# Order of the last softmax and of the first expert block's parts at the border of attention and experts

### Which function is being tuned?

```python
x = L0_attn_x                                    # 4 x 2048 x 256
xn = layernorm(x)
# attention: 16 heads of 64; 4 local (window of 3 buckets), 12 with keys and values sorted by a learned softmax over buckets
dots2 = einsum('buie,buje->buij', bq, concat([bk_sorted, bk])) * 64 ** -0.5
attn2 = softmax(dots2)
attn  = merge_heads(attn2 @ concat([bv_sorted, bv])) @ w_out + b_out
# experts: 64 routed (width 64, top 8 weighted by a softmax router), 2 shared (width 512)
routed = sum_e cw[:, e] * (silu(xn @ W1[e] + B1[e]) @ W2[e] + B2[e])
shared = sum_s silu(xn @ SW1[s] + SB1[s]) @ SW2[s] + SB2[s]
return x + attn + routed + shared
```

### What does the change do?

The steps "max" and "exp" of the last pair's first bank move from behind the last value copies to between the first score bank's copy ("v2", p, 0) and the second score bank ("s", p, 1). The step "g" of the first expert unit moves from behind the second unit's "h" to ahead of it. No step is added or dropped.

```diff
-        s += [("q", p, 1), *first[1], ("op", prev, 3), ("s", p, 0), ("v2", p, 0), ("s", p, 1), ("v2", p, 1), ("v2", p, 2), ("v2", p, 3)]
+        ahead = softmax(p, 0)[:2] if p + 1 == PAIRS else []
+        s += [("q", p, 1), *first[1], ("op", prev, 3), ("s", p, 0), ("v2", p, 0), *ahead, ("s", p, 1), ("v2", p, 1), ("v2", p, 2), ("v2", p, 3)]
...
-    between = {0: [m[0][0], m[0][1], m[1][0], m[1][1], m[0][2], m[0][3], m[1][2], m[1][3]],
+    between = {0: [m[1][0], m[1][1], m[0][2], m[0][3], m[1][2], m[1][3]],
...
+            if n == 1:
+                s.append(("g", *order[0]))
             s.append(("h", k, t))
-            if n > 0:
+            if n > 1:
                 s.append(("g", *order[n - 1]))
```

### What does the profiler show before the change?

How to read it: one execution, slowest core, us unless ns; L and a number is a source line. 1 busy time by engine, 2 the same in 40 slices (tenths; PEclk the granted TensorE clock), 3 DMA queues, 4 the chain that set the end, 5 groups by cost and what they waited for, 6 DMA issues and landing times.

```text
span 483.1 us, 10977 instructions; the slowest of 8 cores (479.9 to 483.1 us)
## 1 busy us (share of the span) xinstructions
PE 468.1 (97%) x3589; PEld 399.6 (83%) x3589; DVE 331.0 (69%) x602; ACT 280.0 (58%) x506; POOL 113.9 (24%) x105
## 2 busy tenths in 40 slices
PE   8899899999999999999999999999999999999994
PEld 8787798988889898898878888888788888888873
DVE  3857778887879868795752425667676677766664
ACT  2657248656686575866776455555555555555542
POOL 4274205004040130301331222222222222222200
PEclk9899999999999999999999999999999999999999
DMA  8943201001010010030120111111111112110003
GB/s 206 303 127 115 79 1 45 2 2 47 2 45 1 2 45 1 3 89 2 26 63 23 31 58 43 45 44 55 55 45 44 45 51 60 44 43 23 1 1 87
DMA packets 12726, 24.28 MB, mean 50 GB/s; under 512 B 1152, under 2 KB 5376, under 8 KB 12544
## 3 DMA queue, kind: packets, MB, share of 16 engines
q1 hardware_dynamic: 12096, 22.42, 15.8%
q10 hardware_dynamic: 576, 1.17, 1.0%
HBM read 20.44 MB, written 1.05 MB: 44 GB/s over the span
## 4 chain that ended last, share of the span: by engine, by line
PE 84%; DVE 7%; issue 3%; ACT 2%; DMA 2%; DVEq 0%; POOL 0%; ACTq 0%; POOLq 0%
PE ps L599 23%; PE ps L601 22%; PE ps L600 22%; PE ps L684 5%; PE ps L762 4%; PE ps L714 3%; PE ps L739 2%; DMA xb<-in_x 2%; PE ps L747 2%; PE ps L729 1%; DVE stats L1043 1%; DVE pr L1133 1%; DVE rmax L1131 1%; PE ps L786 1%; DVE rsum L1142 1%
## 5 line engine op out<-in xcount | busy, mean ns | idle before, releaser
L1003 ACT ACTIVATE slots_l<-ps,consts 128x512 f32<-128x512 f32 x80 | 55.0, 689 | 94.3 <-PE ps L601 93.4
L584 POOL TENSOR_TENSOR mixed_l<-rows_x,mixed_h 128x512 fp32r<-128x512 f32 x40 | 51.8, 1298 | 171.9 <-ACT mixed_h L994 171.9
L1256 DVE TENSOR_TENSOR slots_l<-slots_l 128x512 f32<-128x512 f32 x64 | 44.3, 692 | 55.2 <-ACT slots_l L1003 55.2
L1262 DVE TENSOR_TENSOR wl<-slots_l,wh 128x512 fp32r<-128x512 f32 x80 | 54.9, 686 | 30.5 <-ACT wh L1014 30.5
L599 PE MATMUL ps<-wh,mixed_h 128*128 128x512 f32 x160 | 63.0, 394 | 2.1 <-DVE wl L1262 1.9
L599 PE MATMUL ps<-xh,mixed_h 128*128 128x512 f32 x160 | 62.7, 392 | 0.0
L601 PE MATMUL ps<-wh,mixed_l 128*128 128x512 f32 x160 | 62.6, 391 | 0.0
L600 PE MATMUL ps<-wl,mixed_h 128*128 128x512 f32 x160 | 62.6, 391 | 0.0
L601 PE MATMUL ps<-xh,mixed_l 128*128 128x512 f32 x160 | 62.5, 391 | 0.0
L600 PE MATMUL ps<-xl,mixed_h 128*128 128x512 f32 x160 | 62.3, 389 | 0.0
L579 POOL TENSOR_TENSOR pr<-pr,rinv 128x512 f32<-128x512 f32 x20 | 20.8, 1044 | 150.9 <-DVE rinv L1144 150.9
(11 more groups left out here) (151 smaller groups left out, 946.0 us busy)
## 6 DMA issues: line engine op xcount, KB each, us to landing
rows_x<-in_block_w SPq DMA_DIRECT2D x40, 256.0 KB, 2.6
wst<-in_pair_w SPq DMA_DIRECT2D x8, 512.0 KB, 6.0
rows_x<-slots_l SPq DMA_DIRECT2D x32, 64.0 KB
featw<-in_feat_w SPq DMA_DIRECT2D x1, 1536.0 KB, 18.9
slots_l<-in_x SPq DMA_DIRECT2D x2, 512.0 KB, 13.4
acc<-in_own SPq DMA_DIRECT2D x1, 1024.0 KB, 21.1
out<-acc SPq DMA_DIRECT2D x4, 256.0 KB, 3.0
consts<-in_consts ACTq DMA_DIRECT2D x1, 566.0 KB, 13.3
```

The costliest lines, as they stand in the source:

```text
L584: nc.gpsimd.tensor_tensor(ffn_l[:, k % SLOTS, :], stage[:, k % SLOTS, :], ffn_h[:, k % SLOTS, :].bitcast(F32), ALU.subtract).then_inc(bloc ...
L1003: nc.scalar.activation(hid[:, n % 2, :], psum("h", k, t), ACT.Silu, bias=bias[:, k:k + 1]).then_inc(*free_of(("h", k, t)))
L1256: nc.vector.tensor_tensor(src, src, cwb[:, r % 2, t * FT:(t + 1) * FT], ALU.mult).then_inc(hid_scaled, 1)
L1262: nc.vector.tensor_tensor(gw[:, n % 2, :], hid[:, n % 2, :], gh[:, n % 2, :].bitcast(F32), ALU.subtract).then_inc(g_ready, 1)
```

### What were the times without the change?

| what | value |
|---|---|
| time, median of 3 runs | 486.4 us (485.24 to 486.87) |
| the profiled execution's own time | 484.64 us |
| its span, slowest core | 483.1 us (cores 479.9 to 483.1) |
| TensorE busy | 468.1 us, 97% |
| VectorE, ScalarE, GpSimd busy | 69%, 58%, 24% |
| granted TensorE clock, mean of a core | 0.995 to 1.000 |
| first subtraction of the last pair (L1133) | 243.40 to 244.09 us |

### What was predicted before the run?

TensorE was taken to set the time, with one winnable wait. Exponential 0.5 and exchanged Silu 0.4 gave 0.9 us; 486.4 less 0.9 is 485.5 us, range 484.5 to 486.5.

### Did it help?

About level: a run takes 0.2% less time than it did.

| | before | changed |
|---|---|---|
| median of 17 runs | 486.29 us | 484.95 us |
| ratio to before, 95% interval | | 0.998 (0.9973 to 0.9987) |
| span, slowest core | 483.1 us | 483.1 us |
| range of the cores' spans | 479.9 to 483.1 | 479.4 to 483.1 |
| VectorE, ScalarE, GpSimd busy | 69%, 58%, 24% | 69%, 58%, 24% |

The account below looks back on a forecast made before the run.

Parts of the forecast that it names:

- this hole on TensorE: TensorE's wait between the bias products and the first mixture, 250.68 to 251.50; all but about 0.1 us vanishes, gaining some 0.9.
- TensorE's later work: TensorE's work after the first mixture, without gaps in this stretch, was to start 0.9 us sooner.
- the exchange of the high part with the second Silu: On ScalarE before the first mixture, the high part goes straight behind the first Silu; claimed 0.4 us of the gain.
- the exponential: On ScalarE, the first exponential runs in earlier idle time, so the table load comes sooner; claimed 0.5 us.
- the second Silu, now behind the high part: On ScalarE, it moves to about 250.3 us; nothing on TensorE needs it before 252.
- the way to a slower kernel: On ScalarE, alternating exponential and copy need two more table loads of 1.28 us; time 488.0 us; chance of slower 0.05.

### Why was the prediction right, and by which term it was too high?

The main cause of the measured gain is one wait of TensorE. Before, it stood still for 0.82 us between the bias products and the first product with the experts' second weights, because ScalarE and VectorE delivered the first block's high and low parts too late. With the change they come 0.75 us sooner. From the first bias product to that product it is 1.17 us instead of 1.92, on every core (0.94 is the distance without a wait, so 0.23 us are left), and the whole time fell by 0.2% (ratio 0.998, 0.9973 to 0.9987), 1.0 us of 486.

Point by point:

- That the gain is this hole on TensorE was right. Where the second tile's bias products were put into the hole, with ScalarE's and VectorE's order left alone, the kernel took 485.15 against 486.08 us, as much as was won by the change. That nothing else was won is shown up to the outputs (next point), not behind them.
- That TensorE's later work would move up one to one was right, within the scatter. The mean over the cores of the stretch from the first bias product to the first transposition of the outputs fell from 226.16 to 225.33 us. That is 0.83 us at the far end of 226 us, where 0.75 had been won at the start.
- That the exchange of the high part with the second Silu brings 0.4 us was right. From the start of the first Silu to that of the high part it is 0.78 us instead of 1.16, and with this move alone the gap falls by 0.37 us.
- That the exponential brings 0.5 us was too high; this is the step that was mis-sized. It brought 0.38 us. The prediction let the table load start as soon as the second exponential had ended, at 246.95 us. It started at 247.10 on the same clock, since it waited 0.16 us for the first hidden product: the load stands in ScalarE's queue with the wait of the first Silu ahead of it. So the whole was 0.75 us, where 0.9 had been expected, and of the hole 0.23 us are left from start to start, where about 0.1 had been.
- That the second Silu, now behind the high part, makes nothing late was right. It was put at about 250.3 us; on the clock of the kernel before it ran from 249.71 to 250.38, and the second mixture still follows its bias products at 0.94 us, the distance without a wait.
- That no table loads are added by putting an exponential between two copies was right, so the way to a slower kernel that the prediction named did not come about. The trace has copy, exponential, three copies, exponential with no table load among them; the only idle time is the 0.41 us in which the first exponential waits for its subtraction. The Trainium skill, "ScalarE: Activation LUTs", section "Table sets: the hidden batching unit", says that cheap functions such as copy are in every set; by that rule the trace agrees: from the first exponential to the copies the gap is 0.03 us, and from the copies to the second exponential there is none.

The time predicted was 485.5 us and the range 484.5 to 486.5; 484.95 lies in it. That alone proves little: the range is wider than the effect, and the 486.29 us of the kernel before lie in it too. What bears the prediction out is the mechanism in the trace. The run times gave 0.6 to 1.3 us, which holds the 0.75 of the trace but is centred above it. In the profiled executions the stretch from the first transposition of the outputs to the end was 7.16 us before and 6.48 after, as means of the cores, and it was 6.73 to 7.21 in the five experiments. It is the stores' stretch, and it differs by up to 1.4 us from core to core with the same instructions. Whether the changed kernel gains there by more than chance was not settled. Nor do the other executions settle it: the eight cores' spans, averaged over the 17 executions of the changed kernel, are 481.71 us, against 482.79 and 482.41 in two later measurements of the kernel before. That is a gain of 0.7 to 1.1 us, and these two differ by 0.4 between themselves.

Each half by itself is a matter of 0.4 us, which the times of the slowest core don't separate: with the maximum and exponential alone moved ahead the ratio was 0.9984 (0.9974 to 0.9993), with the high and low parts alone 0.9999 (0.9989 to 1.0009), and each interval holds its 0.4 us. The traces show them, 0.38 and 0.37 us on all eight cores. So do the cores' spans, averaged over the eight cores and the ten or more executions of each kernel: 0.39 us less (0.14 to 0.64) and 0.33 us less (0.10 to 0.56).

### What carries over to other kernels?

On an engine that is 97% busy, look for the few waits it has at the border of two stages, and take the start-to-start distance around each as the measure; a change under a microsecond is exact there and lost in the spans of a single execution. The spans of all cores, averaged over ten executions or more, showed changes of 0.4 us here that the time of the slowest core did not separate. Follow the queue of the engine that ends the wait: moving one item that is not needed yet from ahead of the needed one to behind it is worth its length in the queue, but only until the next input in that queue becomes the late one. What limits the exponential's move here is such an input, the first hidden product, 0.16 us late. The same hole can be closed from the other side, by giving the waiting engine work that it has to do anyway; that needs no other engine to be faster.

### What did the runs show of the hardware?

A hole on TensorE costs more than its length when the clock falls behind it. A hole of 0.82 us before the first mixture left the granted clock at 1.00 on all eight cores of the kernel before. A hole of 2.38 us at the same place, made by four extra Silus on ScalarE, was followed on six of the eight cores by matmuls 0.43 us apart instead of 0.23, the lower of the two clock levels (1.2 instead of 2.4 GHz), and 1.5 us were lost beyond the delay; two cores kept the full clock, and no run shows why these two. With TensorE kept busy in the hole by nine products whose results are not used, the delay being the same, no core lost clock there, and the eight cores' mean span over the executions was 1.1 us shorter than with the hole left empty (1.73 against 2.81 us above the kernel before). The Trainium skill, "Trainium Architecture — The Big Picture", section "What this means for kernel authors", says that TensorE runs at 1.2 or 2.4 GHz depending on recent activity; by that rule the traces agree.

The load of ScalarE's table wasn't hidden under the wait for the data of the function that needs it. On all eight cores of the changed kernel it started only when the first hidden product was there (0.16 us of wait ahead of the 1.28 us load), although its row in the trace names no input.

The end of the kernel scatters by itself. Here are the last two groups of transpositions, core 4 and then core 7 of the one execution of the kernel before, whose spans are 483.0 and 482.7 us:

```profile
476.58 1.03 PE L868 MATMUL ps<-consts,xb 128*128 128x128 f32 x8
478.30 1.07 PE L868 MATMUL ps<-consts,xb 128*128 128x128 f32 x8 [0.69 <-ACT xb L1021]
```

```profile
474.89 1.03 PE L868 MATMUL ps<-consts,xb 128*128 128x128 f32 x8
476.61 1.07 PE L868 MATMUL ps<-consts,xb 128*128 128x128 f32 x8 [0.69 <-ACT xb L1021]
```

Both cores take 1.72 us from the first group to the second, with the same wait. VectorE's last additions, core 4 and then core 7, end at 480.32 and 478.64 us, 2.0 us behind the start of the second group on both.

From the second group to the end it is 4.7 us on core 4 and 6.1 us on core 7. So the difference of 1.4 us lies in the stores, which are what remains. That is more than the change brought.

More of the scatter between the cores comes from the start of the kernel. Here is the table by stretches for 10 to 20 us, core 4 and then core 5 of the same execution of the kernel before:

```profile
10.00:20.00 10.00, 6.33 (x33) 5.57 (x32) 7.78 (x27) 4.53 (x10) 2.91 (x4) 0.83 1.02 355
```

```profile
10.00:20.00 10.00, 7.46 (x42) 5.77 (x41) 8.62 (x31) 6.53 (x14) 0.79 (x2) 1.00 1.01 302
```

The third number from the end is the granted clock. Four of the eight cores have 0.83 there, and their first bias product starts at 249.40 to 250.39 us; the other four have 1.00, and start it at 247.45 to 248.78. In the changed kernel it is 0.66 to 0.68 and 250.89 to 251.45 us on four cores, 1.00 and 247.74 to 248.33 on the others. So the cores of one execution come up to 3.7 us apart to the steps that were changed, from something 230 us earlier, and this is why each core's stretch had to be read from a mark of its own. No run tests whether the clock alone makes that delay.
